# Grouped-query stage: later scores and first sums on TensorE, another order of the splits on POOL and ACT

## The diff under test

TensorE: the second head of output block 2 comes ahead of the scores of batches 0 and 1, and all of block 3 ahead of the scores of batch 2 and the first sum. DVE adds block 3 before it normalises batch 0. ACT rounds the quarters of the next query weights earlier (0 after the first softmax rounding, 1 after the third softmax, 2 and 3 after the fourth), and the attention of batches 1 to 3 last. POOL splits query quarter 0 ahead of the probabilities of batch 2, quarter 1 ahead of those of batch 3, 2 and 3 after them, and the attention parts of batches 1 to 3 at the end. The last unit has the parts of the output weights in those places.

```diff
@@ body_pool
         prob_split(1)
         mask_probs(2)
-        attn_split(0)
-        prob_split(2)
         if early:
             wq_split(n + 1, 0)
+        prob_split(2)
+        attn_split(0)
+        mask_probs(3)
+        if early:
             wq_split(n + 1, 1)
-        mask_probs(3)
-        if z.last:
-            for m in range(1, 4):
+        else:
+            wo_split(n, 1, wo_last)
+        prob_split(3)
+        for m in range(2, 4):
+            if early:
+                wq_split(n + 1, m)
+            else:
                 wo_split(n, m, wo_last)
-        attn_split(1)
-        prob_split(3)
-        if early:
-            wq_split(n + 1, 2)
-            wq_split(n + 1, 3)
-        attn_split(2)
-        attn_split(3)
+        for b in range(1, NB):
+            attn_split(b)
@@ body_act
+        early = not z.last
         softmax(0)
         softmax(1)
         softmax_hi(0)
-        softmax_hi(1)
-        early = not z.last
-        softmax(2)
-        attn_hi(0)
-        softmax_hi(2)
         if early:
             quarters("wq", wq, n + 2, wq_hi, (0,))
+        softmax_hi(1)
+        softmax(2)
+        if early:
+            quarters("wq", wq, n + 2, wq_hi, (1,))
+        softmax_hi(2)
+        attn_hi(0)
         softmax(3)
         if early:
-            quarters("wq", wq, n + 2, wq_hi, (1,))
-        if z.last:
+            quarters("wq", wq, n + 2, wq_hi, (2, 3))
+        else:
             quarters("wo", wo_last, n + 1, wo_hi, range(4))
-        attn_hi(1)
         softmax_hi(3)
-        if early:
-            quarters("wq", wq, n + 2, wq_hi, (2, 3))
-        attn_hi(2)
-        attn_hi(3)
+        for b in range(1, NB):
+            attn_hi(b)
@@ body_dve
         add(2)
+        add(3)
         normalise(0)
-        add(3, 4)
+        add(4)
         normalise(1)
@@ attend (TensorE)
         out(0)
         out(1)
-        out(2, range(0, 1))
+        out(2, range(0, 2))
         scores(n, 0)
         scores(n, 1)
-        out(2, range(1, G))
-        out(3, range(0, 2))
+        out(2, range(2, G))
+        out(3)
         scores(n, 2)
         values(n, 0)
-        out(3, range(2, G))
         out(4)
         scores(n, 3)
```

## What the kernel has to compute

```python
q = (query @ Wq).reshape(b, t, 32, 128)     # query = layernorm(x)
k = (key @ Wk).reshape(b, t, 8, 128)
v = (value @ Wv).reshape(b, t, 8, 128)
q, k = apply_rope(q), apply_rope(k)
logits = einsum('btkgd,bTkd->bkgtT', q, k) * ATTN_MULT
logits = 30 * tanh(logits / 30)
weights = softmax(where(mask, logits, -1e30))
attn = einsum('bkgtT,bTkd->btkgd', weights, v).reshape(b, t, 32 * 128)
x = x + tanh(gate) * (attn @ Wo)
```

## Baseline

| | before |
|---|---|
| time, median of 3 | 3149.94 us |
| profiled execution: time / span | 3149.71 / 3147.9 us |
| TensorE busy over the span | 3051.3 us (97%) |
| POOL busy over the span | 1922.7 us (61%) |
| DVE, ACT busy over the span | 2037.3 (65%), 1228.6 us (39%) |
| stretch 1900 to 2100 us, inside the stage | TensorE 198.64, POOL 151.11, DVE 140.58, ACT 75.44 us of 200; granted clock 1.00 |
| idle before the sum matmuls (L1944, matmuls and weight loads), until POOL's low probabilities | 61.7 us, 77 times |

### Profiler output for the unedited kernel

How to read it: one execution, slowest core, us unless ns; L and a number is a source line. 1 busy time by engine, 2 the same in 40 slices (tenths; PEclk the granted TensorE clock), 3 DMA queues, 4 the chain that set the end, 5 groups by cost and what they waited for, 6 DMA issues and landing times.

```text
span 3147.9 us, 41064 instructions
## 1 busy us (share of the span) xinstructions
PE 3051.3 (97%) x14547; PEld 2453.2 (78%) x14547; DVE 2037.3 (65%) x2509; ACT 1228.6 (39%) x1898; POOL 1922.7 (61%) x1342
## 2 busy tenths in 40 slices
PE   8999889999999998899999999999999999999899
PEld 6888668778787876688888788888888888887677
DVE  4332457777777763576767767676767676767685
ACT  3111255555555552334343434343333333333322
POOL 4232365555555544777777777777877777777344
PEclk9999989999999999899999999999999999999899
DMA  7343510212111124222244232353222442223221
GB/s 222 107 133 108 189 41 27 81 41 81 54 68 54 68 71 155 103 101 99 105 149 168 92 116 91 116 165 140 100 100 107 147 160 93 107 93 122 112 84 54
DMA packets 187911, 332.49 MB, mean 106 GB/s; under 512 B 10584, under 2 KB 103128, under 8 KB 185736
## 3 DMA queue, kind: packets, MB, share of 16 engines
q1 hardware_dynamic: 187784, 330.82, 30.5%
HBM read 255.29 MB, written 75.50 MB: 105 GB/s over the span
## 4 chain that ended last, share of the span: by engine, by line
PE 38%; POOL 10%; issue 5%; DVE 5%; ACT 2%; DVEq 0%; ACTq 0%; POOLq 0%
PE pair L1909 21%; PE pair L1970 8%; POOL g_wq_lo L1612 4%; PE pair L2450 3%; DVE g_rsum L1873 3%; POOL g_prob_lo L1612 3%; POOL g_prob_raw L1706 2%; PE pair L1944 2%; POOL g_at_lo L1612 1%; PE pair L1935 1%; PE pair L1950 1%; DVE g_at_raw L1876 1%; PE pair L2409 1%; ACT g_at_hi L1748 1%; ACT g_prob_raw L1775 1%
## 5 line engine op out<-in xcount | busy, mean ns | idle before, releaser
L1873 DVE RECIPROCAL g_rsum<-pair 128x512 f32<-128x512 f32 x128 | 429.8, 3358 | 115.7 <-PE pair L1944 101.5
L1909 PE MATMUL pair<-g_xn_hi,g_wq_hi 128*128 128x512 f32 x1024 | 401.4, 392 | 3.0 <-POOL g_wq_lo L1612 2.1
L1909 PE MATMUL pair<-g_xn_lo,g_wq_hi 128*128 128x512 f32 x1024 | 400.8, 391 | 0.0
L1909 PE MATMUL pair<-g_xn_hi,g_wq_lo 128*128 128x512 f32 x1024 | 400.4, 391 | 0.0
L1970 PE MATMUL pair<-g_wo_hi,g_at_hi 128*128 128x512 f32 x992 | 386.1, 389 | 0.0
L1970 PE MATMUL pair<-g_wo_lo,g_at_hi 128*128 128x512 f32 x992 | 386.0, 389 | 0.0
L1970 PE MATMUL pair<-g_wo_hi,g_at_lo 128*128 128x512 f32 x992 | 385.9, 389 | 0.0
L1859 DVE SCALAR_TENSOR_TENSOR g_res<-pair,g_tg,g_res 128x512 f32<-128x512 f32 x256 | 190.0, 747 | 213.4 <-PE pair L1970 210.6
L1612 POOL TENSOR_TENSOR g_wq_lo<-g_wq_raw,g_wq_hi 128x1024 fp32r<-128x1024 f32 x129 | 306.9, 2401 | 0.6 <-ACT g_wq_hi L1748 0.6
L1748 ACT ACTIVATE g_q_hi<-g_q_raw 128x512 fp32r<-128x512 f32 x128 | 80.9, 632 | 508.2 <-POOL g_q_raw L1689 508.2
L1689 POOL TENSOR_TENSOR g_q_raw<-g_q_raw,g_rot_b 128x512 f32<-128x512 f32 x128 | 226.4, 1769 | 65.9 <-DVE g_rot_b L1841 65.9
(11 more groups left out here) (250 smaller groups left out, 7149.3 us busy)
## 6 DMA issues: line engine op xcount, KB each, us to landing
g_wq_raw<-in_L_Wq SPq DMA_DIRECT2D x64, 1024.0 KB, 6.7
g_wo_raw<-in_L_Wo SPq DMA_DIRECT2D x62, 1024.0 KB, 6.3
values_split<-c_v SPq DMA_DIRECT2D x64, 256.0 KB, 2.8
keys_split<-c_k SPq DMA_DIRECT2D x32, 512.0 KB, 2.7
xn_turned<-a_x2T SPq DMA_DIRECT2D x16, 1024.0 KB, 7.3
g_k<-keys_split SPq DMA_DIRECT2D x32, 512.0 KB, 3.3
g_v<-values_split SPq DMA_DIRECT2D x32, 512.0 KB, 7.3
c_cx_raw<-in_ctxT SPq DMA_DIRECT2D x16, 512.0 KB, 7.4
```

What stands on the lines that cost most here:

```text
L1873: V.reciprocal(rsum[:, :], p_sum[:, :]).then_inc(rsum_done, 1)
L1909: mm = M(bank[:, :], w[a][:, i, cols], x[b][:, i, :], start=(i == 0 and t == 0), stop=(i == KT - 1 and t == 2))
```

## Expected

TensorE was taken to bound the grouped-query stage; 0.8 to 1.2 us a unit over 31 units with outputs gave 25 to 37 us, less a little for group boundaries: likeliest 3121 us, range 3108 to 3142.

## On the chip

The kernel now needs 1.3% less time.

The changed kernel takes 3106.99 us (median; 3106.3 to 3110.39) against 3149.88 us, a ratio of 0.9866 with a 95% interval of 0.9849 to 0.9883: 42.9 us less, 1.3% faster.

The account below looks back on a forecast made before the run.

Parts of the forecast that it names:

- The path and the three holes: Grouped-query stage: TensorE sets the time; steps of 0.52, 0.45 and 0.53 us instead of 0.23, where POOL had just delivered.
- 0.9 later against 0.4 later, with 0.22 to make good: First sum of batch 0: TensorE comes about 0.9 us later, the probabilities about 0.4, against a hole of 0.22.
- 0.8 reckoned: Batch 3: POOL's split done some 0.8 us before TensorE asks, with one query part (2.4 us) between mask and split.
- the term that failed: Each unit of the grouped-query stage: removing the three holes saves 0.8 us.
- 1.2 as an upper bound: Each unit: up to 1.2 us saved if the slower matmuls behind each hole go too.
- its 0.8 in two ways: Each unit: 52.01 us against 51.2 for 224 matmuls leaves 0.8 us, also visible as the three holes.
- its steady pace of 0.2286 us: TensorE, first sum of batch 0 to last output matmul: 71 steps in 16.23 us, 0.2286 us each.
- The deduction for group boundaries: Boundaries between groups of four batches: a little taken off the gain, as loads may come late there.
- The way to a slower time: ACT's first query quarter rounding waits for its load, holding up probabilities: 1 us a unit more, about 3180 us; slower 0.06.

## Afterwards

### Why the direction was right and the gain was larger than forecast

**The main cause, outright.** In each unit (one key head of a group of four batches) TensorE came to three matmuls before POOL had ended the split that they read, and stood 0.2 to 0.3 us at each: a hole, the part of the step to the next matmul beyond the steady 0.2267 us. The change puts two of the three later and lets POOL finish the third earlier, so TensorE runs without a gap: a unit went from 52.00 to 50.77 us, which is 224 matmuls at 0.2267 us (50.78). From the first to the last query rotation on POOL the stage lost 39.1 us, of the 39.3 by which the two profiled executions differ. With TensorE's order alone the kernel took 3165 us, slower than before, as the hole ahead of batch 3 grew to 1.65 us; with POOL's and ACT's alone it took 3134 us, two holes being left. Only the pair gives 3107.

**The path and the three holes: right.** The forecast said that TensorE sets the time and named the three waits, at the first scores and at the first sums of batches 0 and 3, and POOL as their releaser. The changed trace shows all three gone, with slack close to what had been reckoned: 0.5 us at the first sum of batch 0 (from 0.9 later against 0.4 later, with 0.22 to make good, about 0.3), 1.2 us at batch 3 (0.8 reckoned).

At the scores, though, POOL was only part of the hole. In the kernel before its low query part ended at 1940.55 us; TensorE was due at 1940.49 and started at 1940.78. In between stand two instructions of TensorE's sequencer, at the waits for the low part (L1931) and for the keys (L1933):

```profile
L1931 PEldq FUSED_REGOPS  x1: 37/37/37, 1940.6 to 1940.6; - x1
L1933 PEldq FUSED_REGOPS  x1: 37/37/37, 1940.7 to 1940.7; - x1
```

The first starts only when POOL is done, and from its start to that of the scores it takes 0.19 us. Two of the 30 full units (those with output matmuls and a query projection) lack both instructions, and there the scores of the kernel before start 0.05 us after the low part, not 0.23. In the changed kernel the low part ends 0.61 us ahead of the scores, and the two instructions run at 1921.6 and 1921.7 us, while the matmuls ahead of the scores at 1922.13 still run. So the later place of the scores hides these two as well as POOL's 0.06 us.

**The size: the term that failed.** The forecast counted a hole by its empty time, 0.8 us a unit for the three, gave 1.2 as an upper bound, and took its likeliest time near the low end, a gain of 29 us. The three holes cost 1.23 us a unit. The forecast had got its 0.8 in two ways, but they were no check on each other: its steady pace of 0.2286 us came from the 71 steps behind the first sum of batch 0, which begin with the slow step behind that hole. The pace without holes is 0.2267 us, and over 224 matmuls the difference is 0.43 us, just what was missing. With the scores alone put back to their old place the unit grew by 0.43 us for a hole of 0.29: the step behind a hole takes 0.33 us instead of 0.23, and a few more are some hundredths slow. Removing the hole of batch 3 alone was worth 0.44 us, for a hole of 0.30. The 30 distances from one full unit to the next gave 35.9 us, where 0.8 a unit would have given 24.

How a hole costs more than it shows is seen where weight loads (PEld) stand beside POOL's split, here of batch 0 in the kernel before:

```profile
1945.23 1.29 POOL L1612 TENSOR_TENSOR g_prob_lo<-g_prob_raw,g_prob_hi 128x512 fp32r<-128x512 f32 x1 [0.74 <-ACT g_prob_hi L1748]
```

```profile
1945.91 0.19 PEld L1935 LDWEIGHTS pair<-g_q_hi,g_k 128*128 128x128 f32 x1
1946.57 0.19 PEld L1944 LDWEIGHTS pair<-g_prob_hi,g_ones_r 128*128 128x128 f32 x1 [0.47 <-POOL g_prob_lo L1612]
1946.68 0.19 PEld L1944 LDWEIGHTS pair<-g_prob_lo,g_ones_r 128*128 128x128 f32 x1
```

and in the changed kernel:

```profile
1928.03 0.19 PEld L1945 LDWEIGHTS pair<-g_prob_hi,g_ones_r 128*128 128x128 f32 x1
1928.26 0.19 PEld L1945 LDWEIGHTS pair<-g_prob_lo,g_ones_r 128*128 128x128 f32 x1
```

In the steady run a weight load starts 0.22 us ahead of its matmul (1928.03 for 1928.25), beside the matmul before. The wait holds the load as well: before, it started at 1946.57, 0.05 us after the split's end and 0.01 before its matmul at 1946.58. So the work overlapped with the previous matmul is not overlapped once, and the next matmul follows after 0.33 us. The Trainium skill, in "TensorE: Matmul & The Clock Gate", section "Step-by-step: what each phase is for", says that the engine pulls weight loads ahead of matmuls in flight when the row groups don't conflict or the load goes to the background weight buffer; this trace agrees that loads go ahead, with its 0.22 us, and shows that the lead is lost behind a wait. That the missing lead makes the whole 0.10 us is inferred from these rows; no run took it apart further.

**What the sum left out.** The first unit has no output matmuls to cover a wait; from its last rotation to the next unit's first it took 37.45 us before and 35.75 after, and TensorE's longest wait for POOL's low probabilities in it fell from 5.0 to 2.8 us. In the last unit POOL had three output-weight parts ahead of the split of batch 3. Waits of TensorE there, from 2700 us on (total us, times, longest), before and after:

```profile
PE pair L1944 <- POOL g_prob_lo L1612: 4.6, 1, 4.6
```

```profile
PE pair L1971 <- DVE g_wq_lo L1612: 2.5, 1, 2.5
```

The 4.6 us wait is gone and a new one of 2.5 us takes its place ahead of the last outputs. From the last rotation to the last output matmul this unit went from 73.3 to 71.3 us. These two units bring about 3.7 us that the forecast had not counted.

**The deduction for group boundaries: about 1 us, for another reason.** The forecast took a little off because loads might come late there. The units around the boundaries last 50.68 to 50.86 us in the changed kernel, so no load held them up; but two of these units had taken 51.6 us before, not 52.0, and gained 0.9 us instead of 1.23; in all the 30 distances fall 1.0 us short of 30 times 1.23.

**The way to a slower time: did not come.** It was that the earlier rounding of the first query quarter on ACT would wait for its load. The low probabilities of batch 1 were ready 1.7 us before their sum, and in none of the 30 full units is the step to that sum longer than 0.23 us.

**What the 39.3 us consist of, and what is left open.** Of the difference between the two profiled executions the full units make 35.9 us, the first unit 1.7 and the last 2.0, which is 39.6. The rest is not the change's by anything shown here: 1.6 us less between the first unit's own rotations, a stretch that takes 9.8 to 11.8 us in the six traces, and 1.5 us less ahead of the stage, both before any reordered instruction, and 3.3 us more behind the stage's last output, a stretch that takes 201.1 to 205.4 us in the six traces. The profiled execution of the changed kernel was the longest of its four; the other three, 3106.3 to 3107.5 us, left no trace, so where they were shorter stays open.

### What to carry to other kernels

On a saturated TensorE, look at the distance of matmul starts, not at busy time: a hole of 0.3 us was nearly invisible at 99% busy, and it cost 0.43 us, since the next step is slower too; price holes from the unit's length less matmuls times the steady step, taken where no hole stands just before (here 0.2267 us, not 0.2286). When a wait is a few tenths long, move a few independent matmuls ahead of the reader, but check the later readers on the same producing queue: coming sooner to the next one only moved the wait, and made the kernel slower until the producer's queue was reordered as well.

### What was not expected of the hardware

A stall of TensorE of 0.25 to 0.30 us was followed in each run that had one by a step of 0.33 to 0.34 us instead of 0.2267, and a stall of 1.65 us by the same 0.34: over this range the extra tenth did not grow with the stall. Behind the 4.6 us wait of the last unit in the kernel before it was more: that step took 0.59 us and the next ten 0.43 each, with a granted clock of 0.50 (the 1.2 GHz level) from 2903.2 to 2908.0 us, after 1.00 before the wait.

The scores began 0.23 us after the low query part was done, where the sums began 0.05 us after their split. The trace shows what lies between: two sequencer instructions, started 0.04 and 0.13 us after POOL's end, with the scores 0.09 us behind the second. They cost TensorE nothing where they ran while earlier matmuls were still at work, as in the changed kernel; no run put the waits in another order.
